# Layer 0 scores of eight heads per visit, its products in the common ring; layer 1 values with their sums in one tile, turned by VectorE

### Which function is being tuned?

```python
# x (64, 256, 256), ctx (64, 120, 256), float32; 64 batches
x = x + tanh(g_xattn[0]) * xattn0(layernorm(x), ctx)        # 16 heads of 64 columns, out projection 1024 -> 256
x = x + tanh(g_ffn[0])   * ffn0(layernorm(x))               # dense mixture: softmax gate, 8 experts 256 -> 256
x = x + tanh(g_xattn[1]) * xattn1(layernorm(x), ctx, ctx)   # 16 heads of 16 columns, out projection 256 -> 256
x = x + tanh(g_ffn[1])   * ffn1(layernorm(x))               # 8 experts with SwiGLU, top 2, on the first 512 tokens
# xattn: softmax(q k^T * scale) v, then the projection
```

### What does the change do?

The order list is a new one. A visit to the layer 0 scores now covers eight heads, in all four banks of `scores`, in two halves. The layer 0 products and the last projection move to the ring, and the first projection's sums go to bank 0 of `scores`. In layer 1 the weights of a head are 32 columns: 16 of values and 16 of ones. One bank takes eight heads; VectorE transposes it in blocks of 32 x 32, so that a head's sum stands beside its values, takes the reciprocal, multiplies, and transposes back. ScalarE has no step for the sums of layer 1.

```diff
 ORDER = (
-    ("x_st", 0), ("n_load", 0), ("z_hi", 1), ("n_stat", 0), ("y_ffn", 0), ("y_k", 0), ("y_ffn", 1), ("y_v", 0),
-    ("z_out", 0), ("x_st", 1), ("x_pv", 0), ("x_mul", 0), ("y_ffn", 2), ("x_pv", 1), ("n_norm", 0), ("y_ffn", 3),
-    ("x_st", 2), ("x_pv", 2), ("x_mul", 1), ("x_hi", 0), ("x_mul", 2), ("x_hi", 1), ("y_ffn", 4), ("x_pv", 3),
-    ("y_ffn", 5), ("x_mul", 3), ("x_hi", 2), ("x_pv", 4), ("x_mul", 4), ("x_hi", 3), ("x_hi", 4), ("y_ffn", 6),
-    ("x_pv", 5), ("y_ffn", 7), ("y_stat3", 0), ("n_ctx", 0), ("n_tr", 0), ("x_st", 3), ("y_norm3", 0), ("x_mul", 5),
-    ("n_k", 0), ("x_pv", 6), ("y_tr3", 0), ("p_load", 0), ("x_hi", 5), ("n_k", 1), ("x_pv", 7), ("x_mul", 6),
-    ("x_hi", 6), ("x_mul", 7), ("y_q", 0), ("x_hi", 7), ("n_v", 0), ("y_res", 0), ("x_out", 0), ("y_max", 0),
-    ("x_out", 1), ("x_out", 2), ("y_max", 1), ("x_out", 3), ("n_res", 0), ("p_stat", 0), ("y_maxt", 0), ("n_q", 0),
-    ("n_q", 1), ("y_maxt", 1), ("p_norm", 0), ("n_q", 2), ("n_max", 0), ("n_q", 3), ("p_tr2", 0), ("y_st", 0),
-    ("n_max", 1), ("n_max", 2), ("p_gate", 0), ("n_max", 3), ("n_maxt", 0), ("p_lg", 0), ("y_st", 1), ("n_maxt", 1),
-    ("y_pv", 0), ("y_pv", 1), ("y_mul", 0), ("p_wt", 0), ("y_pv", 2), ("y_pv", 3), ("n_v", 1), ("p_eb", 0),
-    ("y_mul", 1), ("y_hi", 0), ("p_ctx", 0),
+    ("y_ffn", 0), ("x_st", 0), ("n_load", 0), ("y_k", 0), ("y_v", 0), ("y_ffn", 1), ("x_pv", 0), ("x_mul", 0),
+    ("y_ffn", 2), ("x_hi", 0), ("n_ctx", 0), ("n_stat", 0), ("x_pv", 1), ("z_hi", 1), ("y_ffn", 3), ("x_st", 1),
+    ("x_pv", 2), ("n_norm", 0), ("x_mul", 1), ("x_pv", 3), ("x_mul", 2), ("x_mul", 3), ("y_ffn", 4), ("n_v", 0),
+    ("x_hi", 1), ("y_ffn", 5), ("x_hi", 2), ("y_ffn", 6), ("y_ffn", 7), ("y_stat3", 0), ("x_hi", 3), ("n_tr", 0),
+    ("x_pv", 4), ("x_mul", 4), ("x_pv", 5), ("y_norm3", 0), ("x_mul", 5), ("x_pv", 6), ("p_load", 0), ("x_mul", 6),
+    ("n_k", 0), ("y_tr3", 0), ("x_hi", 4), ("x_hi", 5), ("z_out", 0), ("x_pv", 7), ("x_hi", 6), ("x_mul", 7),
+    ("y_q", 0), ("x_hi", 7), ("n_k", 1), ("x_out", 0), ("y_max", 0), ("x_out", 1), ("y_res", 0), ("x_out", 2),
+    ("y_max", 1), ("x_out", 3), ("y_maxt", 0), ("p_stat", 0), ("n_q", 0), ("p_norm", 0), ("y_maxt", 1), ("n_q", 1),
+    ("n_q", 2), ("n_q", 3), ("p_tr2", 0), ("n_max", 0), ("y_st", 0), ("n_max", 1), ("p_gate", 0), ("n_max", 2),
+    ("n_maxt", 0), ("p_lg", 0), ("y_st", 1), ("y_pv", 0), ("y_mul", 0), ("n_v", 1), ("n_max", 3), ("p_wt", 0),
+    ("y_pv", 1), ("n_maxt", 1), ("p_ctx", 0), ("y_mul", 1), ("p_eb", 0), ("y_hi", 0), ("n_res", 0),
 )
 AHEAD = {"n": 1, "x": 0, "p": 0, "y": -1, "z": -2}
 FILLS = ("n_ctx", "n_tr", "n_k", "n_v", "n_q", "n_max", "n_maxt", "p_tr2", "p_gate", "p_lg", "p_ctx", "p_wt", "p_eb",
-         "y_pv", "y_k", "y_v", "y_ffn", "y_tr3", "y_q", "y_max", "y_maxt")
+         "x_pv", "z_out", "y_pv", "y_k", "y_v", "y_ffn", "y_tr3", "y_q", "y_max", "y_maxt")
 NG = 4
...
             each = {"n_max": 2, "y_max": ROWS4}.get(name, 1)
-            jobs += [(name, each * k + o) for o in range(each) if name != "y_pv" or k % 2 == 0]
+            jobs += [(name, each * k + o) for o in range(each)]
     return jobs
...
     "n_ctx", "n_tr", "p_tr2", "p_gate", "p_lg", "p_ctx", "p_wt", "p_eb", "y_k", "y_v", "y_tr3", "y_q"))
-Y_PV = [("y_pv", 0), ("y_pv", 2)]
+X_PV, Y_PV, Y_OUT = [("x_pv", p) for p in range(NPAIR)], [("y_pv", m) for m in range(KD)], ("z_out", 0)
 Y_FFN, Y_MAX, Y_MAXT = ([(name, j) for j in range(n)] for name, n in (("y_ffn", 8), ("y_max", 8), ("y_maxt", 2)))
...
         kbd1 = pair("kbd1", [P, KD, HR1, NK])
-        VX1 = H * P + 4 * DH1 + P
-        vx1 = sb("vx1", [P, VX1])
+        vx1 = sb("vx1", [P, H * P])
+        turned, y_an, y_sums = sb("turned", [P, HR1, S // 32, 32]), sb("y_an", [P, S // 32, HR1, DH1]), sb("y_sums", [P, HR1, S // 32])
         y_nm, y_nmT = sb("y_nm", [P, T, P]), sb("y_nmT", [P, S], F32R)
         y_x3 = sb("y_x3", [P, T, D])
         eb_s = y_x3[:, 0, :]
-        vx1_rows = vx1[:, 0:2 * H * DH1].rearrange("p (j s c) -> p j s c", s=2, c=2 * DH1)
-        ones1 = vx1[:, 2 * H * DH1:2 * H * DH1 + 4 * DH1].rearrange("p (s c) -> p s c", s=2)
+        vx1_rows = vx1[:, 0:2 * H * DH1].rearrange("p (h c) -> p h c", c=2 * DH1)
...
             g = nc.gpsimd
-            for tile, value in ((ident, 0.0), (own_head, 1.0), (x_nm, 0.0), (y_nm, 0.0), (neg_half, -0.5), (eps, EPS), (y_x3, 0.0), (vx1, 0.0)):
+            for tile, value in ((ident, 0.0), (own_head, 1.0), (x_nm, 0.0), (y_nm, 0.0), (neg_half, -0.5), (eps, EPS), (y_x3, 0.0), (vx1, 1.0)):
                 g.memset(tile[:], value).then_inc(const_done, 1)
...
                 ring.full(act, i, Y_V)
-                v_rows = ring.bank(Y_V)[0:NK, 0:D].rearrange("p (j s d) -> p j s d", s=2, d=DH1)
-                for slot in range(2):
-                    last = a.copy(vx1_rows[0:NK, :, slot, DH1 * slot:DH1 * (slot + 1)], v_rows[:, :, slot, :])
-                ring.has_emptied(last, Y_V)
+                ring.has_emptied(a.copy(vx1_rows[0:NK, :, 0:DH1],
+                                        ring.bank(Y_V)[0:NK, 0:D].rearrange("p (h d) -> p h d", d=DH1)), Y_V)
...
             def x_st(i, g):
-                x_scored.wait(act, i, g + 1)
-                if g >= 2:
-                    x_mixed.wait(act, i, 2 * g - 2)
-                exp(g, slice(0, 2), SCALE0, x_probs)
+                for e in (2 * g, 2 * g + 1):
+                    x_scored.wait(act, i, e + 1)
+                    if e >= 2:
+                        ring.full(act, i, X_PV[2 * e - 3])
+                    exp(e, slice(e % 2 * 2, e % 2 * 2 + 2), SCALE0, x_probs)
             def y_st(i, m):
                 y_scored.wait(act, i, m + 1)
                 for e in (2 * m, 2 * m + 1):
                     if e == 2:
-                        y_mixed.wait(act, i, 1)
-                    elif e == 3:
                         ring.full(act, i, Y_PV[0])
...
             def x_pv(i, p):
-                x_mixed.wait(act, i, p + 1)
+                ring.full(act, i, X_PV[p])
                 if p >= 2:
-                    x_attn.wait(act, i, p - 1)
-                invert(pv[p % 2][64:128, :], inv[:, p % 2, :], x_logged, x_recip, i, p + 1)
-
-            def y_pv(i, e):
-                if e % 2 == 1:
-                    m = e // 2
-                    ring.full(act, i, Y_PV[m])
-                    invert(ring.bank(Y_PV[m])[64:128, :], inv[:, m, :], y_logged, y_recip, i, m + 1)
+                    ring.empty(act, i, X_PV[p - 2])
+                invert(ring.bank(X_PV[p])[64:128, :], inv[:, p % 2, :], x_logged, x_recip, i, p + 1)
             def x_attn_split(i, p):
-                x_attn.wait(act, i, p + 1)
+                ring.empty(act, i, X_PV[p])
                 a.copy(q[0][:, p, :], an[:, p % 3, :]).then_inc(x_attn_hi.sem, 1)
             def y_attn_split(i, m):
-                ring.empty(act, i, Y_PV[m])
+                y_attn.wait(act, i, m + 1)
                 a.activation(q1[0][:, m, :], an[:, m, :], ACT.Identity,
...
+                at = g % 2 * 2
                 for u in range(2):
                     cols, p = slice(u * S, (u + 1) * S), 2 * g + u
                     for a, b in ((0, 0), (1, 0), (0, 1)):
                         for o in range(2):
                             rows = slice(64 * o, 64 * o + 64)
-                            t_.matmul(scores[0:NK, o, cols], keys(rows, p)[a], queries(rows, p)[b],
+                            t_.matmul(scores[0:NK, at + o, cols], keys(rows, p)[a], queries(rows, p)[b],
                                       start=a + b == 0, stop=False)
                     for o in range(2):
                         rows = slice(64 * o, 64 * o + 64)
-                        ins = t_.matmul(scores[0:NK, o, cols], ident_r[rows, p:p + 1].broadcast_to([64, NK]),
+                        ins = t_.matmul(scores[0:NK, at + o, cols], ident_r[rows, p:p + 1].broadcast_to([64, NK]),
                                         nmT[rows, :], start=False, stop=True)
...
                 ring.all_empty(pe, i, X_MAXT)
-                if g >= 1:
-                    x_probs.wait(pe, i, g)
-                scores_of_quad(g, lambda rows, p: both(kT, rows, p, ALL),
-                               lambda rows, p: both(q, rows, p, ALL), x_nmT).then_inc(x_scored.sem, 1)
+                for e in (2 * g, 2 * g + 1):
+                    if g >= 1:
+                        x_probs.wait(pe, i, e - 1)
+                    scores_of_quad(e, lambda rows, p: both(kT, rows, p, ALL),
+                                   lambda rows, p: both(q, rows, p, ALL), x_nmT).then_inc(x_scored.sem, 1)
             def y_st(i, m):
                 ring.all_empty(pe, i, Y_MAXT)
                 if m == 0:
-                    y_made.wait(pe, i, 0)
                     x_made.wait(pe, min(i, B - 2) if isinstance(i, int) else i, 2)
...
                 x_probs.wait(pe, i, p // 2 + 1)
-                if p == 0:
-                    ring.all_empty(pe, i, X_V)
-                if p >= 2:
```

(79 more changed lines are left out.)

### What did one profiled run look like?

How to read it: one execution, slowest core, us unless ns; L and a number is a source line. 1 busy time by engine, 2 the same in 40 slices (tenths; PEclk the granted TensorE clock), 3 DMA queues, 4 the chain that set the end, 5 groups by cost and what they waited for, 6 DMA issues and landing times.

```text
span 4107.3 us, 95418 instructions
## 1 busy us (share of the span) xinstructions
PE 3985.3 (97%) x32788; PEld 3282.9 (80%) x32788; DVE 2786.6 (68%) x6496; ACT 2242.6 (55%) x4201; POOL 1061.3 (26%) x1303
## 2 busy tenths in 40 slices
PE   5999999999999999999999999999999999999968
PEld 4788888888888888888888888888888888888845
DVE  4667667666766766766766766666676676676646
ACT  4555555555555565565555555555556556556521
POOL 2222222222322322222222222232232222222210
PEclk9999999999999999999999999999999999999979
DMA  2000000000000000000000000000000000000001
GB/s 84 14 15 9 15 14 9 15 14 12 11 14 12 11 15 14 9 15 14 9 15 14 9 15 14 11 13 14 12 11 14 15 9 15 14 9 15 10 18 61
DMA packets 57907, 64.80 MB, mean 16 GB/s; under 512 B 5232, under 2 KB 54672, under 8 KB 57104
## 3 DMA queue, kind: packets, MB, share of 16 engines
q10 hardware_dynamic: 34688, 32.52, 2.6%
q1 hardware_dynamic: 23184, 31.81, 2.3%
HBM read 47.01 MB, written 17.30 MB: 16 GB/s over the span
## 4 chain that ended last, share of the span: by engine, by line
PE 94%; DVE 3%; issue 1%; ACT 1%; DMA 1%; POOL 0%; DVEq 0%; SPq 0%; POOLq 0%; ACTq 0%
PE g L660 29%; PE g L666 16%; PE scores L660 12%; PE scores L802 11%; PE g L816 6%; PE scores L756 6%; PE scores L785 3%; PE g L723 3%; DVE x_nm L1064 2%; PE g L680 2%; PE scores L760 1%; PE g L734 1%; PE scores L789 1%; PE g L741 1%; PE g L690 1%
## 5 line engine op out<-in xcount | busy, mean ns | idle before, releaser
L581 ACT ACTIVATE prob<-scores 120x1024 f32<-120x1024 f32 x512 | 510.9, 1024 | 382.1 <-PE scores L760 249.6
L1027 DVE TENSOR_TENSOR an<-scores,inv 64x256 f32<-64x256 f32 x1024 | 424.4, 414 | 289.8 <-ACT inv L604 281.9
L459 POOL TENSOR_TENSOR q_lo<-an,q_hi 128x256 fp32r<-128x256 f32 x512 | 371.8, 731 | 753.5 <-ACT q_hi L620 752.6
L1125 DVE SCALAR_TENSOR_TENSOR x<-g,lg_w,x 128x256 f32<-128x256 f32 x1024 | 494.9, 483 | 103.3 <-PE g L660 72.2
L802 PE MATMUL scores<-prob,vx 120*128 120x256 f32 x2048 | 540.6, 386 | 3.6 <-DVE an L1027 2.4
L660 PE MATMUL g<-ew_hi,yT_hi 128*128 128x512 f32 x1024 | 488.6, 477 | 0.6 <-DVE x L1117 0.6
L802 PEld LDWEIGHTS scores<-prob,vx 120*128 120x128 f32 x2048 | 367.0, 189 | 72.5 <-issue 3.7
L1064 DVE TENSOR_REDUCE y_nm<-g 128x4 f32<-128x480 f32 x512 | 301.0, 650 | 173.5 <-PE g L734 173.5
L604 ACT ACTIVATE inv<-inv 64x512 f32<-64x512 f32 x640 | 404.0, 631 | 20.3
L660 PE MATMUL g<-ew_lo,yT_hi 128*128 128x512 f32 x1024 | 405.6, 396 | 0.0
L660 PE MATMUL g<-ew_hi,yT_lo 128*128 128x512 f32 x1024 | 403.0, 394 | 0.0
(11 more groups left out here) (207 smaller groups left out, 9668.9 us busy)
## 6 DMA issues: line engine op xcount, KB each, us to landing
x_in<-in_x ACTq DMA_DIRECT2D x64, 256.0 KB, 2.9
out<-y_x SPq DMA_DIRECT2D x64, 256.0 KB, 2.1
ctx_in<-in_ctx ACTq DMA_DIRECT2D x128, 120.0 KB, 2.4
wk_s<-in_gu SPq DMA_DIRECT2D x8, 512.0 KB, 3.5
wk_s<-in_wq SPq DMA_DIRECT2D x1, 1024.0 KB, 4.8
wv_s<-in_wo SPq DMA_DIRECT2D x1, 1024.0 KB, 4.7
wk_s<-in_ew SPq DMA_DIRECT2D x1, 1024.0 KB, 4.9
wv_s<-in_ew SPq DMA_DIRECT2D x1, 1024.0 KB, 4.9
```

What stands on the lines that cost most here:

```text
L459: g.tensor_tensor(q[1][:, p, :], an[:, p % 3, :], q[0][:, p, :].bitcast(F32), ALU.subtract).then_inc(x_attn_lo.sem, 1)
L581: a.activation(prob[:, e % 2].rearrange("p o u s -> p (o u s)"), scores[0:NK, banks, :].rearrange("p o c -> p (o c)"), ACT.Exp, scale=scal ...
L1027: ins = v.tensor_tensor(dst[64 * o:64 * o + 64, :], pvo[0:64, cols], inv[:, k, cols], ALU.mult)
L1125: ins = v.scalar_tensor_tensor(out=x1[:, t, :], in0=ring.bank(Y_FFN[j])[:, o * D:(o + 1) * D], scalar=lg_w[:, t, 2 * n + o:2 * n + o + 1], ...
```

### How long did it take before?

| what | before |
|---|---|
| time, median of 3 | 4108.32 us |
| profiled execution, own time | 4109.0 us |
| its span | 4107.3 us |
| instructions | 95418 |
| TensorE matmul busy | 3985.3 us (97%) |
| TensorE weight load busy | 3282.9 us (80%) |
| VectorE busy | 2786.6 us (68%) |
| ScalarE busy | 2242.6 us (55%) |
| GpSimd busy | 1061.3 us (26%) |

### Faster or slower?

The edit saved 2.3% of the run time.

| what | before | after |
|---|---|---|
| time, median of 4 | 4108.42 us | 4013.22 us (4012.21 to 4015.90) |
| ratio | | 0.9769, 95% interval 0.9752 to 0.9786 |
| profiled execution, own time | 4109.0 us | 4012.21 us |
| its span | 4107.3 us | 4010.5 us |
| VectorE busy | 2786.6 us | 2960.7 us |

What follows compares the result with a forecast made beforehand. The prediction took TensorE to bound the kernel where the change acts. From 4108 us it took 125 us of matmuls and 5 us of gaps, and added 17 us of stalls: 3995 us, range 3973 to 4042.

Steps and rivals of the forecast that it cites:

- TensorE bounds the kernel; only its time counts: Mid-run window of 62 us: TensorE busy 61.63 us, VectorE 42.48, ScalarE 35.25, so only TensorE time can move the end much.
- 125 us for the matmuls and 5 us of gaps: Layer 1 values: 4096 records in 249.8 us become 2048 in 125 us, plus some 5 of 9.4 us issue gaps.
- ScalarE loses 157 us, VectorE gains 110 us, and neither sets the end: Layer 1 sums: ScalarE drops two Ln and two Exp per batch, VectorE nets +1.7 us per batch; neither sets the end.
- 2.2 us for which a layer 0 product holds its bank: Ring of four banks, nine more fills per batch: each layer 0 product holds its bank about 2.2 us, longer in a queue.
- 17 us of stalls, most likely at the second transpose of xn: Normalised rows ready near 2024.7, TensorE there near 2025.0: 0.2 to 0.3 us of stalls per batch, some 17 us.
- Slower if TensorE stalls 2.2 us per batch: Ring and longer VectorE chain stall TensorE 2.2 us per batch, 140 us; kernel about 4118 us; chance of slower 0.05.

### Why was the prediction right, and where its steps missed?

**The main cause.** The kernel went from 4108.4 to 4013.2 us because layer 1 has half the value matmuls, on an engine that is busy 96 to 97% of the time. With each of them issued twice and all else as changed, it took 4121.2 us: 108 us of TensorE time, more than the whole gain of 95 us. But the halving alone loses. With it in the old order the kernel took 4142.9 us. TensorE then stands waiting between its two visits, for the gate's weights and for the exponentials, which gives back 110 us, and in some batches the granted clock falls to half behind these waits, some 40 us more. With two other steps of TensorE moved between the visits it took 4031.2 us. And that move alone, with the old values, took 4183.9 us, as the old chain through ScalarE holds the bank that TensorE wants next. The gain is the halved matmuls, the work that fills the wait between them, and the bank that one transpose of 0.71 us frees, together.

**"TensorE bounds the kernel; only its time counts": right.** TensorE's busy time fell by 124 us, its idle time rose by 27 us, and the span fell by the difference. VectorE's 174 us more did not set the end.

**"125 us for the matmuls and 5 us of gaps": right in mechanism, too large.** Issuing the matmuls twice cost 108 us, and from start to start layer 1's values are 1.73 x 64 = 111 us shorter than before. From first start to next start a visit took 1.865 us with 32 records and 1.00 us with 16. So a record costs 54 ns and a visit 0.13 us beside (0.865/16; 1.00 - 16 x 0.054), and there are two visits per batch either way. The forecast halved the busy time of the group, and with it that part too, which stays. This is the term of the sum that was mis-sized: 130 us forecast, 108 to 111 us measured.

**"ScalarE loses 157 us, VectorE gains 110 us, and neither sets the end": the step that failed.** The busy times were near (ScalarE - 198 us with its other steps, VectorE's chain + 129 us), but a chain off the busiest engine decides when its banks come free. With layer 1's old chain in the new order the kernel took 4260.7 us, 139 us above the kernel with equally many matmuls and the new chain. TensorE waited 75 us for the bank that the old multiplies free, and 59 us for another bank that ScalarE empties behind Ln and Exp. The prediction costed the removal of Ln and Exp at nothing, and took the order list as neutral; both were needed. It had no reason why the halved matmuls would not gain by themselves. That its number held is luck in so far as the change brought the order with it. (It also gave 2.2 us for which a layer 0 product holds its bank, where its own terms add up to 2.05 us; the sum does not use it.)

**"17 us of stalls, most likely at the second transpose of xn": right in size by offsets, wrong in place.** With 108 us taken off, 13 us came back. The second transposes take 0.50 us to the next start against 0.44 before. The loss per batch is 0.43 us behind the transposes ahead of the gate, 0.56 us at layer 0's products, which now run in pairs and triples and take banks of the ring, 0.5 us at the context's values and 0.30 us at the row maxima. Against it stand 0.36 us in the scores of layer 0, visited twice rather than four times, 0.34 us at the gate, 0.38 us at the experts and 0.49 us at the two projections. The forecast had neither these gains nor these losses, so that the 17 us came near the 13 us by luck. The 0.43 us come from two engines at once: one half of the normalising step took up to 1.39 us in place of 0.41 us whenever GpSimd's addition of the residual started 0.06 us ahead of it, and TensorE's row maxima waited for the work that stood behind it in VectorE's queue. With the addition moved back, no such half is above 0.81 us and the kernel took 4000.6 us. The Trainium skill, "SBUF — State Buffer", Who interferes with whom, says of GpSimd and a VectorE instruction that uses both ports, as tensor_scalar can: "Whoever issues first gets the shared pair for the whole instruction". The trace agrees that the half does not get done before the addition is: it takes 0.40 us alone, and ended 0.15 us behind an addition of 1.30 us.

**"Slower if TensorE stalls 2.2 us per batch": did not occur in the change.** In the change a batch took 59.31 us. With layer 1's old values and chain in the new order it did occur: a batch took 63.27 us, 2.3 us more than with the new chain and equally many matmuls (60.95 us).

What is left open: of the 18 us between the kernel with layer 1 and the two moves (4031.2 us) and the whole change (4013.2 us), no run tells how much is due to four banks of scores, how much to the ring, and how much to the rest of the order. That was not tried.

### What carries over to other kernels?

Where one engine is full, price a change by its busy union, but take the fixed part of a visit off first, from two visits of different length. Then look at what the removed time had covered: the other engines' chains keep their length, and a shorter visit uncovers them unless other work is put between. And read a bank's release, not an engine's busy share, to see what a chain off the full engine is worth: count in what stands ahead of the chain in its engine's order, here two exponentials ahead of Ln (1.2 us of the 3.4 us for which the bank was held).

### What did the runs show of the hardware that was not expected?

- Float32 matmuls of 256 columns with weights of 120 x 32, side by side in four column groups, took 1.00 us for 16 records and 1.865 us for 32, which makes 54 ns per record (two records each) and 0.13 us per visit.
- A VectorE transpose in 32 x 32 blocks took 713 ns for 128 x 512 float32 out of PSUM and 446 ns for 128 x 256 in SBUF.
- Two waits of 0.68 and 1.13 us close together (1.69 us busy of 3.50) were followed by a granted clock of 0.50 for 3.3 us, in some batches and not in others; the mean clock of that kernel was 0.981, of the others 0.990 to 0.993.
- A VectorE tensor_scalar of 0.40 us took 1.39 us when a GpSimd tensor_tensor of 1.30 us had started 0.06 us before, in 63 batches of 64.
